# TensorE multiplies constants where it would wait, and the work at the start and at the seam between attention and experts is reordered

## The diff under test

At the start: the first rows are loaded in two halves with statistics on each; the weights of q and k are split ahead of those of v and o, and the router's and biases' copies go ahead of all splits. In the last graph VectorE takes the routing of the graph before ahead of the projection, and takes two tiles' statistics early. After it, ScalarE instead of GpSimd normalises the last rows, tile by tile, with TensorE transposing each as it comes; the table of blocks is interleaved with the last gates and slots; in the second stage block 0's first layer goes ahead of block 1's transposes. At six places TensorE multiplies constants or old data into a bank that nobody reads then.

```diff
@@ fill, TensorE
+                def idle_small(n):
+                    for _ in range(n):
+                        pe.matmul(bank[6][:, 0:P], ones_bf[:], ones_bf[:], start=True, stop=True)
+
+                def idle_wide(n):
+                    for _ in range(n):
+                        pe.matmul(bank[7][:], qk_hi[:, 0, 0:P], qk_hi[:, 0, :], start=True, stop=True)
+
+                pe.wait_ge(ones_made, 1)
+                idle_small(24)
                 pe.wait_ge(ident_made, 1)
 
...
-                xnT(0)
                 pe.wait_ge(loaded, 16 * SMALL_LOADS)
                 for c in range(C):
                     pe.transpose(bank[7][:, c * E:(c + 1) * E], router_rows[:, c * P:(c + 1) * P], ident[0:E, 0:E])
...
                     at = C * E + c * (E + 3)
                     i = pe.transpose(bank[7][:, at:at + E + 3], b_rows[:, c * P:(c + 1) * P], ident[0:E + 3, 0:E + 3])
                 i.then_inc(router_psum, 1)
-                pe.wait_ge(lo_made, 3)
+                idle_small(52)
+                xnT(0)
+                pe.wait_ge(lo_made, 2)
                 pe.wait_ge(router_made, 1)
                 pe.wait_ge(xnT_hi_ready, 2)
                 pe.wait_ge(xnT_lo_ready, 2)
                 for u in range(2 * C):
                     qk(0, u)
+                pe.wait_ge(lo_made, 3)
@@ fill, SyncE
-                sp.dma_start(x_norm[:], tiles(x_rows, 0)).then_inc(xnorm_loaded, 16)
+                sp.dma_start(x_norm[:, 0:2], tiles(x_rows, 0)[:, 0:2]).then_inc(first_half, 16)
+                sp.dma_start(x_norm[:, 2:T], tiles(x_rows, 0)[:, 2:T]).then_inc(xnorm_loaded, 16)
@@ fill, ScalarE
+                weights_hi("qk")
                 apply1(0, True)
-                weights_hi("qkv")
                 for c in range(C):
                     xnT(0, c)
-                weights_hi("o")
+                weights_hi("vo")
                 act.wait_ge(router_made, 1)
@@ fill, VectorE
-                stats1(0, True)
-                weights_lo("qkv", 0)
-                for c in range(C):
-                    xnT(0, c)
-                weights_lo("o", 3)
+                dve.wait_ge(first_half, 16)
+                for t in range(2):
+                    dve.bn_stats(st["1"][:, t, :], x_norm[:, t, :])
+                dve.wait_ge(xnorm_loaded, 16)
+                norm_stats("1", x_norm, 0, True, range(2, T))
...
+                weights_lo("qk", 0)
+                for c in range(C):
+                    xnT(0, c)
+                weights_lo("vo", 2)
@@ last graph, VectorE
+                    if last:
+                        for c in range(C):
+                            route_in(g - 1, c)
+                        projected(g, 0)
+                        residual(g, 1 - q, 0)
+                        dve.wait_ge(x1_ready, 2 * g + 1)
+                        for t in range(2):
+                            dve.bn_stats(st["2"][:, t, :], x1[:, 1 - q, t, :])
+                        projected(g, 1)
+                        residual(g, 1 - q, 1)
+                        stats2(g, 1 - q, range(2, T))
+                        route_choose(g - 1)
+                        return
@@ seam, GpSimd
-                        wait_apart(pool, root_step[n], 2 * g + 2)
-                        pool.tensor_scalar(rstd_plus[:], rstd[n][:], 1.0, 1.0, ALU.mult, ALU.add)
                     pool.wait_ge(root_step[n], 2 * g + 2)
                     pool.tensor_tensor(norm_bias[n][:], neg_mean[n][:], rstd[n][:], ALU.mult).then_inc(rstd_ready[n], 1)
+                    if n == "2":
+                        pool.tensor_scalar(rstd_plus[:], rstd[n][:], 1.0, 1.0, ALU.mult, ALU.add).then_inc(plus_ready, 1)
...
                 root("2", G - 1, xn2_ready)
-                apply2(G - 1, 1, G // 2 - 1)
                 write_ids(G - 1, 1, G // 2 - 1)
                 scatter(G - 2, 0)
+                pool.wait_ge(xn2_last, T)
                 scatter(G - 1, 1)
@@ seam, ScalarE
-                experts(range(EARLY_MATS, EARLY_MATS + 4))
+                experts(range(EARLY_MATS, 2 * E))
                 route_exp(G - 2)
-                experts(range(EARLY_MATS + 4, 2 * E))
+                act.wait_ge(rstd_ready["2"], G)
+                act.wait_ge(scattered[1], rows_of(1, G // 2 - 1))
+                for t in range(T):
+                    act.activation(rows[:, 1, t, 0:D], x1[:, 1, t, :], ACT.Identity, bias=norm_bias["2"][:, t:t + 1],
+                                   scale=rstd["2"][:, t:t + 1]).then_inc(xn2_last, 1)
                 route_in(G - 1)
                 route_logits(G - 1)
                 route_exp(G - 1)
                 base(G - 1, 1)
 
@@ seam, VectorE
-                experts(range(EARLY_MATS, EARLY_MATS + 2))
                 for c in range(C):
                     route_in(G - 1, c)
-                experts(range(EARLY_MATS + 2, EARLY_MATS + 4))
+                experts(range(EARLY_MATS, EARLY_MATS + 4))
                 route_choose(G - 1)
-                finish_routing(G - 1, 1)
 
...
+                dve.wait_ge(rank_psum, G)
+                dve.tensor_tensor(place[:], bank[2][:, 0:T * E].rearrange("p (t e) -> p t e", t=T),
+                                  carry[:].unsqueeze(1).to_broadcast([P, T, E]), ALU.add).then_inc(last_step, 1)
+                dve.wait_ge(last_step, 1)
+                dve.tensor_tensor(carry[:], carry[:], bank[2][:, T * E:(T + 1) * E], ALU.add).then_inc(ranks_read, 1)
+                for k in range(2):
+                    i = dve.tensor_tensor(place_top[:, k], place[:], is_top[:, k], ALU.mult)
+                i.then_inc(last_step, 1)
...
@@ seam, TensorE
+                idle_wide(16)
                 route_ranks(G - 2)
                 pe.wait_ge(ranks_read, G - 1)
-                route_in(G - 1, 1)
+                for t in range(T):
+                    pe.wait_ge(xn2_last, t + 1)
+                    for c in range(C):
+                        i = pe.transpose(bank[2 + c][:, t * P:(t + 1) * P], rows[:, 1, t, c * P:(c + 1) * P], ident[:])
+                        if t == T - 1:
+                            i.then_inc(xn2T_psum, 1)
                 route_logitsT(G - 1)
                 route_logits(G - 1)
+                idle_wide(7)
                 route_ranks(G - 1)
-
+                idle_wide(16)
                 pe.wait_ge(rows_found, 1)
                 for n, found in enumerate((block_row, not_early)):
                     for h in range(H):
...
                 i.then_inc(experts_turned, 1)
+                idle_wide(14)
@@ experts: ScalarE, VectorE, TensorE
                 x_hi(0, 0)
+                hidden(0, 0)
                 x_hi(1, 1)
-                hidden(0, 0)
...
                 x_lo(0, 0)
+                pick(0, 0, 0)
+                hidden_lo(0, 0)
                 x_lo(1, 1)
-                hidden_lo(0, 0)
-                pick(0, 0, 0)
...
                 turn_rows(0, 0, 0)
+                layer1(0, 0)
                 turn_rows(1, 1, 0)
-                layer1(0, 0)
```

More of the change, by code:

```diff
@@ L206, in build_program @@
             var_ready = {n: sem(f"var{n}_ready") for n in "12"}
+            plus_ready = sem("plus_ready")
             rstd_ready = {n: sem(f"rstd{n}_ready") for n in "12"}
@@ L275, in build_program @@
             rows_zeroed = sem("rows_zeroed")
+            first_half = sem("first_half")
+            ones_made = sem("ones_made")
+            xn2_last = sem("xn2_last")
+            last_step = sem("last_step")
             experts_hi = sem("experts_hi")
@@ L361, in more_constants @@
                     pool.memset(b2_rows[:].bitcast(F32), 0.0).then_inc(b2_zeroed, 1)
-                    pool.memset(ones_bf[:], 1.0)
                     pool.iota(expert_no[:], [[1, E]], 0, 0, allow_small_or_imprecise_dtypes=True)
@@ L580, in base @@
                 def base(g, q):
-                    act.wait_ge(xn2_ready, g + 1)
+                    if isinstance(g, int) and g == G - 1:
+                        act.wait_ge(xn2_last, T)
+                    else:
+                        act.wait_ge(xn2_ready, g + 1)
+                    act.wait_ge(plus_ready, g + 1)
                     for t in range(T):
@@ L636, in vector_attention @@
             def vector_attention(dve):
+                dve.memset(ones_bf[:], 1.0).then_inc(ones_made, 1)
                 dve.memset(ones[:].bitcast(F32), 1.0)
@@ L648, in lo_of, with norm_stats @@
                     return dve.tensor_tensor(dst, src, hi.bitcast(F32), ALU.subtract)
-                def norm_stats(n, src, g, first=False):
-                    for t in range(T):
+                def norm_stats(n, src, g, first=False, some=range(T)):
+                    for t in some:
                         i = dve.bn_stats(st[n][:, t, :], src[:, t, :])
@@ L663, in stats1, with stats2 @@
                     norm_stats("1", x_norm, g, first)
-                def stats2(g, q):
+                def stats2(g, q, some=range(T)):
                     dve.wait_ge(x1_ready, 2 * g + 2)
```

(53 more changed lines are left out.)

## The program it belongs to

```python
x = x + gnn(layernorm(x), adj)     # x: 32 graphs x 512 nodes x 256, adj: 32 x 512 x 512
x = x + moe(layernorm(x))          # 16384 tokens, 8 experts

def gnn(x, mask):
    v = relu(x @ Wv + bv); q = relu(x @ Wq + bq); k = relu(x @ Wk + bk)
    scores = einsum('bnh,bmh->bnm', q, k)
    att = softmax(scores * mask - NEG * (1.0 - mask), axis=2)
    return relu(einsum('bnm,bmh->bnh', att, v) @ Wo + bo)

def moe(tokens):
    probs = softmax(tokens @ router_w.T); rw, re = top_k(probs, 2)
    rw = rw / max(rw.sum(-1), 1e-12)
    out = tokens
    for e in range(8):             # combine: rw scattered over the 8 experts
        out = out + combine[:, e] * (gelu(tokens @ w1[e] + b1[e]) @ w2[e] + b2[e])
    return out
```

## Where the time went without the edit

| what | us |
|---|---|
| time, median of 3 runs | 1468.83 (1468.35 to 1470.11) |
| the profiled execution's own time | 1467.6 |
| its span | 1465.9 |
| busy in the span: PE, DVE, ACT, POOL | 1380.8, 1176.8, 1035.8, 951.9 |
| PE busy in 0 to 20 | 5.58 |
| PE busy in 60 to 100, in the midst of attention | 40.00 |
| PE busy in 910 to 940 | 8.12 |
| PE's granted clock in 910 to 920, 920 to 930, 930 to 940, 940 to 950 | 0.59, 0.50, 0.50, 0.70 |
| four ACT activations of 128x256 (L584, at 902.57) | 2.07 |

### Its profile

One profiled execution on the slowest core, in us unless ns is written; L12 is line 12 of the kernel. 1 busy time (PEld: TensorE's weight loads), 2 busy tenths in 40 slices (PEclk: granted clock), 3 DMA queues, 4 the chain that ended last, 5 costly groups with the idle time before them and its releaser, 6 DMA issues. The chain is left out here.

```text
span 1465.9 us, 38263 instructions
## 1 busy us (share of the span) xinstructions
PE 1380.8 (94%) x9726; PEld 1250.6 (85%) x9727; DVE 1176.8 (80%) x3608; ACT 1035.8 (71%) x2130; POOL 951.9 (65%) x1079
## 2 busy tenths in 40 slices
PE   5999999999999999999999996599999999999992
PEld 4888888888888888988988885499999999999991
DVE  5889989989989988898898886577777767766661
ACT  4677777777777777777777675477777777777770
POOL 3435555555555555655655656588888888888886
PEclk9999999999999999999999998599999999999996
DMA  7634344344344344344434331498888888898875
GB/s 233 218 109 145 124 138 144 124 138 142 127 138 141 129 136 143 129 135 142 130 134 139 134 125 68 129 177 148 146 153 147 144 145 146 142 143 141 140 110 62
DMA packets 146290, 203.10 MB, mean 139 GB/s; under 512 B 14325, under 2 KB 103304, under 8 KB 146248
## 3 DMA queue, kind: packets, MB, share of 16 engines
q0 software_dynamic: 52560, 75.73, 29.0%
q1 hardware_dynamic: 93508, 126.77, 28.1%
q10 hardware_dynamic: 182, 0.15, 0.1%
HBM read 110.12 MB, written 92.48 MB: 138 GB/s over the span
## 5 line engine op out<-in xcount | busy, mean ns | idle before, releaser
L1305 POOL DMA_INDIRECT out_rows<-y,token x270 | 424.9, 1574 | 94.2 <-issue 46.5
L433 POOL DMA_INDIRECT rows_dram<-rows,slot x256 | 260.8, 1019 | 104.1 <-issue 103.8
L399 POOL TENSOR_SCALAR var_eps<-mv 128x4 f32<-128x4 f32 x64 | 12.5, 195 | 248.6 <-DVE x L902 150.2
L1440 PE MATMUL bank<-xT_hi,now 128*128 128x256 f32 x540 | 164.4, 304 | 0.0
L508 ACT ACTIVATE qk_hi<-bank,bias_qkv 128x512 fp32r<-128x512 f32 x128 | 88.1, 688 | 104.5 <-PE bank L1023 104.5
L1442 PE MATMUL bank<-xT_hi,now 128*128 128x256 f32 x540 | 152.8, 283 | 0.0
L1440 PE MATMUL bank<-w_hi,h_hi 128*128 x540 | 152.7, 283 | 0.0
L1441 PE MATMUL bank<-xT_lo,now 128*128 128x256 f32 x540 | 152.4, 282 | 0.0
L1441 PE MATMUL bank<-w_lo,h_hi 128*128 x540 | 152.4, 282 | 0.0
L1442 PE MATMUL bank<-w_hi,h_lo 128*128 x540 | 151.9, 281 | 0.0
L1021 PE MATMUL bank<-v_hi,w_hi 128*128 128x256 f32 x512 | 149.0, 291 | 0.0
(11 more groups left out here) (214 smaller groups left out, 4818.8 us busy)
## 6 DMA issues: line engine op xcount, KB each, us to landing
xrow<-rows_dram SPq DMA_DIRECT2D x135, 272.0 KB, 3.5
adj_t<-in_adj SPq DMA_DIRECT2D x32, 1024.0 KB, 5.9
x_norm<-in_x SPq DMA_DIRECT2D x32, 512.0 KB, 3.9
x_res<-in_x SPq DMA_DIRECT2D x32, 512.0 KB
out_rows<-x SPq DMA_DIRECT2D x32, 512.0 KB, 2.9
out_rows<-y,token POOLq DMA_INDIRECT x270
w_lo<-in_L_ffn_w SPq DMA_DIRECT2D x16, 256.0 KB, 5.9
rows_dram<-rows,slot POOLq DMA_INDIRECT x256, 2.4
```

The costliest lines, as they stand in the source:

```text
L433: pool.indirect_dma_start(rows_dram, bass.IndirectOffsetOnAxis(ap=slot[:, q, k, t:t + 1], axis=0), rows[:, q, t, :], None).then_inc(scatte ...
L1305: pool.indirect_dma_start(out, bass.IndirectOffsetOnAxis(ap=token[:, s, t:t + 1], axis=0), y[:, s, t, :], None, compute_op=ALU.add).then_i ...
L1440: pe.matmul(dst, a_hi, b_hi, start=start, stop=False)
```

## Timing with the edit

Run time stayed within half a per cent, down by 0.23%.

The changed kernel takes 1464.01 us, median of 7 runs (1462.48 to 1467.37); the kernel before, in 7 runs on the same chips, takes 1467.64 (1464.90 to 1470.11). The ratio is 0.9977, 95% interval 0.9967 to 0.9986: 3.6 us faster, where 12 were forecast, and outside the range given. The profiled execution took 1466.03 us, its span is 1464.3. It is one of the two longest of the seven, and the two have the lowest mean granted clock, 0.980 against 0.983 to 0.985 in the other five.

A forecast was written before the change was run, and what follows sets the result against it. The end was taken to follow GpSimd's first row add by about 515 us, with attention bound by TensorE. 4 us at the start plus 8 at the seam made 12: 1468.8 to 1456.8 us, range 1451.5 to 1463.

The forecast's parts named there:

- The end follows the first row add: From the seam on: GpSimd's 270 row adds run with hardly a pause, so the end is the first add plus about 515 us.
- Four us at the start: Fill at the start: new order removes about 3 us, full clock at most 2; 4 us counted, kept through TensorE-bound attention.
- strongest counter-case: Fill matmuls run slowly, real ones queue behind; table and first block several us later, time 1472; slower given 0.04.
- Root at most 2.67 us earlier: Seam: GpSimd, free since 908.3, is kept busy by its scatter until then, so root starts at most 2.67 us earlier.
- The routing's input 6 us earlier: Seam: ScalarE's applies (about 2.1 us for 3.28) and tile-by-tile transposes at full clock bring xn2T about 6 us earlier.
- Routing and table of blocks keep it, less 1 to 2 us of queueing behind the constants: Seam: routing and table keep the gain of about 6 us; queueing takes 1 to 2 us back.
- Block 0's first layer ahead of block 1's transposes, 2.9 us: Second stage's start: first hidden layer no longer waits for block 1's transposes, ending 2.9 us behind block 0's.
- One us more by the full clock in the first blocks: Seam, first blocks: the full clock gives about 1 us more towards the first row add.

## Review

### Why 12 us were forecast and 3.6 came

**Main cause.** The last graph's routing delivers block 0 to the second stage 4.9 us earlier. Block 0's transposes begin 70.27 us instead of 75.20 behind the last load of an adjacency matrix, an event ahead of all that was changed at the seam; it is 69.0 to 71.0 in six kernels with the new seam, two of them with a part of it put back, against 74.9 and 75.2 in the two with the old one. Putting block 0's first layer ahead of block 1's transposes then gives 1.6 back, so the first row add, and with it the end, moves by 3.3. The start of the program and the multiplied constants add nothing: with all six groups of constants taken out the ratio to before is 0.9976, with them 0.9977; with the change of the start alone it is 0.9999 (0.9991 to 1.0008), which leaves room for 1.3 us at most.

**The end follows the first row add: right.** The prediction had 515 us from GpSimd's first row add to the end. It was 515.2 before and 515.3 after, and 514.0 to 515.3 in all eight kernels.

**Four us at the start: failed, 0 measured.** The step was that the new order takes away about 3 us of TensorE's wait for the biases, that a full clock saves at most 2 more, and that attention keeps all of it. The clock's part came: from the first product to the scores of graph 0 it is 8.46 us instead of 10.32. The wait's part did not. The wait for the biases is gone, but ScalarE now splits two weights ahead of the first rows, which are ready at 11.5 instead of 10.8. TensorE is then in the midst of 52 constant matmuls, 4.64 us from 10.03 on, and transposes the rows at 14.50 instead of 10.91, so that the first product starts at 17.20 instead of 16.89. Without the constants it starts at 15.38, half of the 3 us, but at half clock. The scores come at 25.66 instead of 27.21, and at 25.93 without the constants. Attention did not keep this either: in the changed kernel's trace a fall of the clock in graph 0 and another near 815 us took these 1.55 us and 1.6 more, and in the kernel with the start alone one fall near 815 took its 1.0. What such a fall costs, two kernels show whose programs are the same up to the second stage and whose scores both begin at 24.97: the one whose clock fell in graph 0 (0.73 from 34.5 to 39.5, against 1.00) has its third adjacency load at 60.17, the other at 58.88. The prediction had named queueing behind the constants as its strongest counter-case, but priced it at the seam.

**Root at most 2.67 us earlier: right.** Root is GpSimd's inverse square root of the last graph's variances, and the step was that GpSimd's scatter of the graph before keeps it from starting sooner. It begins 2.2 us earlier against the last adjacency load (46.75 us behind it instead of 48.91), and GpSimd's work for the graph before now ends just when it begins.

**The routing's input 6 us earlier: mis-sized, 4.8.** The input is the last graph's normalised rows, transposed and split into halves, and the step was that ScalarE's faster normalisation, tile by tile, and transposes at full clock save the rest. Root gives 2.2, one sum that GpSimd now takes behind the bias instead of ahead of it 0.3, and normalisation, transposes and splits shrink from 7.0 to 4.6. The full clock on the transposes that the step counted did not come: the granted clock is 0.50 from 913 to 917, and eight transposes took 2.07 us. No single part carries the whole. With the normalisation put back to GpSimd block 0 comes 0.7 us later, with VectorE's old order in the last graph 0.5 later. What the rest of the 4.9 us is worth one by one was not run. By the traces 1.1 of it comes from VectorE's new order even where GpSimd normalises: its four tiles took 3.28 us beside a busy VectorE and 2.17 beside an idle one.

**Routing and table of blocks keep it, less 1 to 2 us of queueing behind the constants: right.** It is 4.7 us at the choice of experts and 4.9 at block 0, though the constants stand in the way twice: without them block 0 comes another 1.3 us earlier.

**Block 0's first layer ahead of block 1's transposes, 2.9 us: failed, minus 1.6.** The step was that block 0's first layer, and with it the first add, no longer waits for block 1's transposes. The first layer did start earlier, 2.12 us behind block 0's transposes instead of 3.64, of which 1.49 are now a wait for its own halves. But the add needs block 0's second layer, and TensorE still takes block 1's and block 2's transposes and all of block 1's first layer ahead of it. Those wait for rows and halves of their own (0.77 and 0.41 us), and ScalarE now does block 0's GELU before block 1's halves. In four kernels with the new order, and no constants in these waits, block 0's second layer began 10.3 to 11.1 us behind its transposes, in the three with the old order 8.6 to 9.3. With the old order alone put back the kernel took 1459.46 us, ratio 0.9964 to the kernel before (0.9950 to 0.9978).

**One us more by the full clock in the first blocks: failed, nothing.** The constants at the seam end before block 0 comes, TensorE waits 2.15 and 1.49 us, and from 936 to 945 the granted clock is 0.50, that is 1.2 GHz; both first layers run in it. With 22 more constant matmuls in those very waits the clock stayed at 1.00, the first add came 2.8 us earlier, and the kernel took 1459.90 us, ratio 0.9962 (0.9948 to 0.9975). The intervals of this one and of the old block order overlap with that of the changed kernel, so the medians alone do not rank them; the timelines do.

What stays open: whether the fall of the clock in graph 0 belongs to the new start. It shows in three of the six profiled kernels with the constants at the start and in neither of the two without them. The old block order together with constants in the waits of the first blocks was not run.

### What to carry to other kernels

Look for where constant matmuls end: those that ended before the first blocks came left them at a granted clock of 0.50, those in the very waits held it at 1.00. They also stand in order: here 52 of them kept ready rows waiting for 3 us and gave back about as much. Moving an operation forward helps only as far as what its consumer needs next; follow the order of the engine down to the instruction that its consumer waits for, here past block 1's first layer to block 0's second. Differences of 1 to 2 us in a run of 1465 are better measured from a common event shortly before the change than from the end.

### What the runs showed of the hardware

Equal waits of TensorE do not always bring its clock down. After 2.58 us of idling the granted clock went to 0.65 in the kernel before and stayed at 1.00 in the changed kernel with VectorE's old order in the last graph; near 815 us, after 2.0 and 2.1 us, it stayed at 1.00 in the kernel before and fell to 0.66 in the changed one, worth 1.6 us; in graph 0, after waits of 1.05 and 0.53 us with transposes between them, it fell to 0.73 in one of two kernels with the same program up to there and stayed at 1.00 in the other, worth 1.3 us. What decides is not shown. The Trainium skill, "TensorE: Matmul & The Clock Gate", Part 1, says that the gate's watching runs freely and does not start with the kernel, so that the same kernel shows different numbers of slow matmuls from run to run. By that rule, carried over from the rise of the clock to its fall, these differences are chance, and the traces agree in so far as equal code showed both.

GpSimd's four tiles of 128x256 took 3.28 us while VectorE was busy for 2.73 us of them, and 2.17 while it was idle. The difference sits in one tile: beside the idle VectorE each took 0.55 to 0.56 us, before the change the first three took 1.72 together and the last, from 915.1 on, 1.59. Just then, from 915.08 on for 1.29 us, VectorE made the low halves of a weight matrix in two subtractions. The Trainium skill, "SBUF — State Buffer", "SBUF: two separate sides", says that a VectorE operation with two SBUF inputs and a GpSimd operation that reads SBUF lock each other out. The two subtractions are of that kind, and the 1.0 us that the last tile took longer agree; no run moved them alone.
